# Layer 0's distances in four stacked products with the routing in its old order, and a second mixture that begins with 16 full tiles planned from 13 groups

## The chip, the cores and the metric

The kernel runs on one core of one Trainium2 chip. The metric is the device time of one execution in microseconds (us). Before the change three runs gave 1811.65, 1815.73 and 1817.96, median 1815.73. The engines are PE (TensorE, matrix products and transposes), DVE (VectorE), ACT (ScalarE), POOL (GpSimd) and SP (SyncE, which here issues DMAs).

## The reference, cut to what matters

64 graphs of 128 nodes with 128 features pass through four blocks, each added to `x` after a layer norm of its input:

```python
x = x + L0_gnn(layernorm(x), adj)    # conv over 17 taps, distances, messages, a GRU
x = x + L0_ffn(layernorm(x))         # mixture of 8 experts, top 2, gelu
x = x + L1_gnn(layernorm(x), adj)    # attention with edges as bias
x = x + L1_ffn(layernorm(x))         # rope attention, then mixture of 8 experts, top 2, silu
```

What the change touches in the first block is the distance between the nodes of one graph, in a space of three dimensions:

```python
s = x @ w_se.T + b_se                                  # (64, 128, 3)
sq = jnp.sum(s * s, axis=-1)
dist = sq[:, :, None] + sq[:, None, :] - 2.0 * jnp.einsum('bnd,bmd->bnm', s, s)
A = jnp.exp(-dist) * mask
```

and in the last block it touches the way in which rows reach the experts:

```python
x = x + y @ wo.T                                       # end of the rope attention
flat = rmsnorm(x, ln2_w).reshape(-1, C)
probs = softmax(flat @ router_w.T)
tp, ti = top_k(probs, 2); tp = tp / (tp.sum(-1, keepdims=True) + 1e-9)
out = sum over experts e of weights[:, e] * ((silu(flat @ w1[e].T) * (flat @ w3[e].T)) @ w2[e].T)
return x + out
```

## The kernel before, in words

The work is cut into NG = 16 groups of GB = 4 graphs, W = 512 node columns. Each stage is a block in which every engine has its own list of instructions, written out by hand in a Python `step(g, par)` per engine; semaphores tie the lists together, and an engine does its list strictly in order. `over_groups` unrolls the first and last steps and loops over the rest.

**Layer 0** (`layer0`, the block from L473). In step g PE does for group g the first convolution, the projection `w_se` to 3 rows (L602), transposes of the adjacency, products of the GRU gates, the messages (L615), then the distances: for each of four graphs three fp32 products with 3 rows, `s3` by `s3`, `half3` by `s3sq` and `s3sq` by `half3` (L621 to L623), twelve in all. They stand ahead of the second convolution, 17 taps of three products each (`mm3`, L116 to L118: high and low parts in fp32r). Between the taps stand pieces of the routing of group g-2: behind tap 2 `rows_in` (L237, transposes of the normalised rows), behind tap 5 `route_logits`, behind tap 14 `positions` (L254 to L260, where each row goes in its expert's list). ACT makes `s3` (Identity) and `s3sq` (Square) ahead of `h1_hi`. DVE has at the step's beginning `row_norm` of group g-2 (L326 to L335), then `gru_out` of g-1 (L308, L313), the statistics of the next group, `order_experts` (from L340) and `choose` of g-2, `place` (L375 to L381, ends in the slots `slot_i`), and then `half_lo` (L814), the low part of a piece of the second mixture's weights. POOL has `gru_diff` of g-1 (L388), `front` of g+1 (L872, L874), `send` of g-2 (L401, eight indirect DMAs, one for each graph and each of the two experts chosen), `shifted` of g+1 (L880) and `row_scale` of g-1 (L1216, the reciprocal square root that `row_norm` waits for).

The routing of the last groups of layer 0 runs inside the first tiles of the **first mixture** (`layer0`'s second block), whose first 16 tiles are planned after group 12 (`EARLY`, `EARLY_R`, `plan_early`). A tile is 512 rows of one expert; there are 39 (NTILE).

**Rope attention** (`rope_attention`, L1676). Its loops run over NG+3 steps, so that all sixteen groups are routed and sent in it: in step g ACT does `row_norm` (L2017) of group g-2 once all sends of group g-4 are in memory (the semaphore `sent` counts both halves together), PE `rows_in` (L1881), DVE `order_experts`, `choose` and, one step later, `place` (L2153 to L2172), POOL `row_scale` (L2277), elementwise work on the rotated heads (L2285, L2291) and `send` (L2301) in pieces of 1, 1, 4 and 2.

**Second mixture** (`layer1_ffn`, L2343), a block of its own with its own buffers. PE counts the rows of each expert (L2480), DVE plans all 39 tiles (L2575 to L2598), SP fetches rows (L2398) and four blocks of weights and goes on as buffers come free: XR = 8 tiles of rows, WR = 4 of weights, HR = 6 of split hidden values. A tile is three slices; each is a gate product, an up product and an output product, each a `mm3` on 512 columns. POOL stores the weighted rows with four indirect DMAs per tile (L2624). `residual` of group g is added in tile g+2. Behind the tiles the two halves of each row are fetched, added and written out.

## Time and profile before

| what | value |
|---|---|
| median of three runs | 1815.73 us |
| the profiled execution | 1816.75 us |
| its span | 1814.9 us |
| granted TensorE clock, mean over the span | 0.915 |
| busy: PE, DVE, ACT, POOL | 1563.9, 1345.4, 993.8, 864.4 us |
| DMA | 234.52 MB, mean 129 GB/s |
| instructions | 31895 |

### The profile page before, as it was taken

The numbers are of one execution on the slowest core, as the hardware profiler recorded it, in microseconds if no ns is written. First come the engines' busy times: TensorE is split into PE (matmuls) and PEld (weight loads), VectorE is DVE, ScalarE is ACT, GpSimd is POOL, SyncE is SP. The second block draws the span as 40 slices with busy tenths as digits, with TensorE's granted clock in tenths as the row PEclk, the third lists the DMA queues.
The fourth block names the chain that finished last, engine by engine and source line by source line (L and its number), as shares of the span: only waits on it lengthen the run. The fifth ranks groups of instructions, "written<-read, shape, count | busy, mean of one in ns | idle before, by whom it ended". The sixth has DMA issues, their size and how long they took to land. (4 is left out here: it accounts for less than half of the span.)

```text
span 1814.9 us, 31895 instructions
## 1 busy us (share of the span) xinstructions
PE 1563.9 (86%) x9012; PEld 1294.3 (71%) x9012; DVE 1345.4 (74%) x3674; ACT 993.8 (55%) x2202; POOL 864.4 (48%) x823
## 2 busy tenths in 40 slices
PE   5899999999959992899999995988888639999970
PEld 3677777777747881788888884877777538888860
DVE  3566767676669983888888875799898528877764
ACT  2333232323237884777777774877677326666650
POOL 1135454545433004766666304488777525555550
PEclk9999999999889995999999996999899569999995
DMA  7865555555238872333333201121112146676638
GB/s 206 248 160 150 121 150 119 148 121 148 58 130 254 289 262 76 64 60 59 58 58 58 48 17 35 27 63 53 50 51 64 35 175 230 229 237 234 237 109 278
DMA packets 143064, 234.52 MB, mean 129 GB/s; under 512 B 21142, under 2 KB 77210, under 8 KB 137830
## 3 DMA queue, kind: packets, MB, share of 16 engines
q1 hardware_dynamic: 113878, 198.21, 37.8%
q0 software_dynamic: 28928, 33.87, 7.7%
q10 hardware_dynamic: 144, 1.11, 0.2%
q8 instruction: 49, 0.80, 0.2%
q14 instruction: 65, 0.53, 0.1%
HBM read 126.62 MB, written 91.53 MB: 120 GB/s over the span
## 5 line engine op out<-in xcount | busy, mean ns | idle before, releaser
L2624 POOL DMA_INDIRECT halves<-f_yr,f_xr x156 | 153.1, 981 | 153.5 <-DVE f_yr L2562 114.8
L1463 ACT ACTIVATE a_probs<-a_scores,a_top 128x128 f32<-128x128 f32 x512 | 163.7, 392 | 77.8 <-DVE a_top L1563 76.2
L401 POOL DMA_INDIRECT rows<-g_row,g_slot_i x128 | 130.8, 1022 | 149.7 <-DVE g_slot_i L381 115.4
L1652 POOL DMA_INDIRECT x_sb<-results,slot_at x104 | 162.1, 1559 | 33.3 <-issue 25.0
L1559 DVE SCALAR_TENSOR_TENSOR a_scores<-a_adj,a_w_edge,a_bank 128x128 f32<-128x128 f32 x512 | 143.1, 341 | 33.7 <-PE a_bank L118 33.5
L2301 POOL DMA_INDIRECT rows<-a_row,a_slot_i x128 | 126.9, 991 | 53.3 <-issue 48.2
L1371 PEld LDWEIGHTS a_bank<-a_v_ones,a_probsT 128*128 128x128 f32 x1024 | 125.3, 193 | 0.1
L1371 PE MATMUL a_bank<-a_v_ones,a_probsT 128*128 128x17 f32 x1024 | 124.4, 254 | 0.0
L116 PE MATMUL g_bank<-g_h_hi,g_conv_hi 128*128 128x512 f32 x272 | 120.9, 444 | 0.0
L116 PE MATMUL a_bank<-a_k_blocks,a_q_hi 128*128 128x512 f32 x192 | 115.6, 602 | 0.0
L117 PE MATMUL g_bank<-g_h_lo,g_conv_hi 128*128 128x512 f32 x272 | 115.0, 423 | 0.0
L118 PE MATMUL g_bank<-g_h_hi,g_conv_lo 128*128 128x512 f32 x272 | 114.2, 420 | 0.0
L2551 DVE TENSOR_TENSOR f_work<-f_work,f_bank 128x512 f32<-128x512 f32 x117 | 80.4, 687 | 38.1 <-PE f_bank L118 38.1
L2513 ACT ACTIVATE f_h_hi<-f_work 128x512 fp32r<-128x512 f32 x117 | 74.0, 632 | 61.5 <-DVE f_work L2551 61.5
L2555 DVE TENSOR_TENSOR f_h_lo<-f_work,f_h_hi 128x512 fp32r<-128x512 f32 x117 | 81.2, 694 | 24.8 <-ACT f_h_hi L2513 18.2
L116 PE MATMUL f_bank<-f_xt_hi,f_wt 128*128 128x512 f32 x234 | 96.1, 411 | 3.1 <-DMA f_wt<-w_dram 3.1
L118 PE MATMUL f_bank<-f_xt_hi,f_wt 128*128 128x512 f32 x234 | 92.2, 394 | 0.0
L117 PE MATMUL f_bank<-f_xt_lo,f_wt 128*128 128x512 f32 x234 | 92.0, 393 | 0.0
L1563 DVE TENSOR_REDUCE a_top<-a_scores 128x4 f32<-128x512 f32 x128 | 87.8, 686 | 4.4
L2507 ACT ACTIVATE f_work<-f_bank 128x512 f32<-128x512 f32 x117 | 69.9, 598 | 34.8 <-PE f_bank L118 34.8
L1643 POOL DMA_INDIRECT a_fresh<-results,slot_at x24 | 23.5, 977 | 132.1 <-POOLq L95 125.4
L1996 ACT ACTIVATE a_probs<-a_bank,a_top 128x128 f32<-128x128 f32 x256 | 73.6, 385 | 18.6 <-DVE a_top L2190 18.5
(414 smaller groups left out, 4858.1 us busy)
## 6 DMA issues: line engine op xcount, KB each, us to landing
f_wt<-w_dram SPq DMA_DIRECT2D x39, 1152.0 KB, 7.6
rows<-vacant SPq DMA_DIRECT2D x128, 260.0 KB
f_xr<-rows SPq DMA_DIRECT2D x78, 260.0 KB, 4.1
f_wt<-w_dram SPq DMA_DIRECT2D x39, 513.5 KB, 5.0
results<-f_yr SPq DMA_DIRECT2D x39, 256.0 KB, 4.3
w_dram<-g_split SPq DMA_DIRECT2D x32, 288.0 KB, 2.5
a_k_blocks<-a_k_split SPq DMA_DIRECT2D x128, 64.0 KB
a_k_blocks<-a_k_split SPq DMA_DIRECT2D x64, 128.0 KB
```

Of the source, the lines that this page charges most:

```text
L116: t.matmul(out, w_hi, x_hi, start=start, stop=False)
L117: t.matmul(out, w_hi, x_lo, start=False, stop=False)
L118: return t.matmul(out, w_lo, x_hi, start=False, stop=stop)
L401: p.indirect_dma_start(rows, bass.IndirectOffsetOnAxis(ap=slot_i[:, par, k, b:b + 1], axis=0), row[:, par, b, k, :], None).then_inc(sent[p ...
L1371: i = t.matmul(p_o[b // 2][:, o:o + HD + 1], probsT[:, u % 2, bass.ts(h, N)], v_ones[:, par, b, head * VH // H, :], start=True, stop=True)
L1463: i = a.activation(probs[:, u % 2, bass.ts(h, N)], src[:, bass.ts(h, N)], ACT.Exp, bias=top[:, u % 2, h:h + 1])
L1559: i = v.scalar_tensor_tensor(scores[:, u % 2, bass.ts(h, N)], adj[:, par, b, :], w_edge[:, head:head + 1], p_s[u % 2][:, bass.ts(h, N)], A ...
L1563: v.tensor_reduce(top[:, u % 2, :], four(src[:, :]), AX.X, ALU.max, negate=True).then_inc(sg["top"], 1)
L1652: p.indirect_dma_start(x_sb[:, GB * g + b, :], None, io["results0"], bass.IndirectOffsetOnAxis(ap=c["slot_at"][:, at:at + 1], axis=0), com ...
L2301: p.indirect_dma_start(rows, bass.IndirectOffsetOnAxis(ap=slot_i[:, par, k, b:b + 1], axis=0), row[:, par, b, k, :], None).then_inc(sent[p ...
L2555: v.tensor_tensor(h_lo[:, u % HR, :], h[:, u % 4, :], f(h_hi[:, u % HR, :]), ALU.subtract).then_inc(sg["h_lo"], 1)
L2624: p.indirect_dma_start(halves, bass.IndirectOffsetOnAxis(ap=tile_row(n, b, D + 1, D + 2).bitcast(U32), axis=0), yr[:, n % YR, b, :], None, ...
```

## The change

Layer 0. The projection `w_se` is laid out three times (67 columns, at 0, 32 and 64), so that one product gives three copies of `s`. ACT writes them into one buffer of 67 rows with two sides: rows 0 to 2 hold `s` on both sides, rows 32 to 34 the squares on the left and -0.5 on the right, rows 64 to 66 -0.5 on the left and the squares on the right; all other rows are zero. One product per graph then gives what three gave. It stands behind tap 1 of the second convolution. The routing pieces on PE move from taps 2, 5 and 14 to 5, 8 and 15; on ACT and DVE the weights' halves move ahead; on POOL `row_scale` moves between the sixth and the seventh send.

```diff
+SQ_A, SQ_B, SK = 32, 64, 67
+                def distances(g):
+                    t.wait_ge(sg["s3"], g + 1)
+                    t.wait_ge(sg["s3sq"], rise(g, 1, 2))
...
+                    for b in range(GB):
+                        i = t.matmul(p_dist[:, bass.ts(b, N)], s_pair[:, 0, bass.ts(b, N)], s_pair[:, 1, bass.ts(b, N)],
+                                     start=True, stop=True)
+                    i.then_inc(sg["dist"], 1)
...
-                    t.matmul(p_s[0:3, :], w_se[:, :], xc[:, par, :], start=True, stop=True).then_inc(sg["s_out"], 1)
+                    t.matmul(p_s[0:SK, :], w_se[:, :], xc[:, par, :], start=True, stop=True).then_inc(sg["s_out"], 1)
...
-                    for b in range(GB):
-                        cols = bass.ts(b, N)
-                        t.matmul(p_dist[:, cols], s3[:, cols], s3[:, cols], start=True, stop=False)
-                        t.matmul(p_dist[:, cols], half3[:, cols], s3sq[:, cols], start=False, stop=False)
-                        i = t.matmul(p_dist[:, cols], s3sq[:, cols], half3[:, cols], start=False, stop=True)
-                    i.then_inc(sg["dist"], 1)
...
-                        if has(g - 2) and k == 2:
+                        if k == 1:
+                            distances(g)
+                        if has(g - 2) and k == 5:
                             rows_in(t, g - 2, par)
-                        if has(g - 2) and k == 5:
+                        if has(g - 2) and k == 8:
                             route_logits(t, g - 2)
-                        if has(g - 2) and k == 14:
+                        if has(g - 2) and k == 15:
                             positions(t, g - 2, par)
```

ACT (the two lines of `s3` and `s3sq` ahead of `h1_hi` go) and the weights' half, which on ACT moves from ahead of `cv_hi` to directly behind `ex`:

```diff
                     a.activation(h1_hi[:, :, PAD:PAD + N], four(h1[:, :]), ACT.Copy).then_inc(sg["h1_hi"], 1)
...
+                    a.activation(s_pair[0:3, :, :], p_s[0:3, :].unsqueeze(1).to_broadcast([3, 2, W]), ACT.Identity,
+                                 bias=b_se[0:3, :]).then_inc(sg["s3"], 1)
+                    a.activation(s_pair[SQ_A:SQ_A + 3, 0, :], p_s[SQ_A:SQ_A + 3, :], ACT.Square, bias=b_se[SQ_A:SQ_A + 3, :]).then_inc(sg["s3sq"], 1)
+                    a.activation(s_pair[SQ_B:SQ_B + 3, 1, :], p_s[SQ_B:SQ_B + 3, :], ACT.Square, bias=b_se[SQ_B:SQ_B + 3, :]).then_inc(sg["s3sq"], 1)
```

DVE does `half_lo` directly behind `front_norm`, ahead of the planning and `order_experts`, and no longer behind `place`. POOL:

```diff
                     if has(g - 2) and g < NG - 1:
-                        send(p, g - 2, par)
+                        send(p, g - 2, par, 0, 6)
+                    if has(g - 1):
+                        row_scale(p, g - 1)
+                    if has(g - 2) and g < NG - 1:
+                        send(p, g - 2, par, 6, 8)
                     if has(g + 1):
                         shifted(g + 1, 1 - par)
-                    if has(g - 1):
-                        row_scale(p, g - 1)
```

Layer 1. `rope_attention` and `layer1_ffn` become one function `layer1` with two blocks; the routing's buffers and semaphores belong to both. The rope loops end at step NG. The sends' semaphore is split by half:

```diff
             def row_norm(a, r, par):
...
-                    a.wait_ge(sent[par], parity(r, par, 16 * 2 * GB))
+                    a.wait_ge(sent[par][0], parity(r, par, 16 * GB))
...
             def row_twin(a, r, par):
                 a.wait_ge(sg["r_rows"], r + 1)
+                if has(r - 2):
+                    a.wait_ge(sent[par][1], parity(r, par, 16 * GB))
```

In rope step 15 (group 12 placed) PE counts, DVE plans the tiles 0 to 15 from the first 13 groups, full tiles only, and behind the loop it adds back and takes the statistics of group 15:

```diff
+        EARLY, EARLY_R = 16, NG - 4
...
+                    if isinstance(g, int) and g - 3 == EARLY_R:
+                        plan_early(v)
+                        owners(v, 6, 0, EARLY)
+                        addresses(v, 9, 0, EARLY, 0.0)
...
+                add_back(NG - 1)
+                v.wait_ge(sg["added"], NG)
+                row_stats(v, NG - 1)
```

In the mixture the pieces that are left stand between the slices u (three to a tile): on PE `positions` of group 14 at u = 2, `rows_in`, `route`, `positions` and `counts` of group 15 at 8, 11 and 14; on ACT its exponents at 2 and 13, `row_norm`, `row_in` and `row_twin` at 6 and 8; on DVE as follows, and on POOL the sends of 13 to 15 among the first stores:

```diff
+                    if u == 2:
+                        place(v, p_front, LAST - 1, 0)
+                    if u == 11:
+                        order_experts(v, p_front, LAST)
+                    if u == 12:
+                        choose(v, LAST, 1)
+                    if u == 14:
+                        counted(v, p_front, 2, 0.0)
+                        place(v, p_front, LAST, 1)
+                    if u == 16:
+                        plan_late(v, PLAN_A)
+                    if u == 17:
+                        owners(v, PLAN_A + 4, EARLY, NTILE)
+                    if u == 19:
+                        addresses(v, PLAN_A + 7, EARLY, NTILE, taken[:, 0:1])
+                    if k == 2 and EARLY <= n < EARLY + NG:
+                        residual(n - EARLY)
...
+            row_scale(p, LAST)
+            send(p, LAST - 2, 0, 8)
+            send(p, LAST - 1, 0, 8)
+            store(0)
+            store(1)
+            store(2)
+            send(p, LAST, 0, 4)
+            store(3)
+            send(p, LAST, 4, 8)
+            for n in range(4, NTILE):
+                store(n)
```

SP fetches tiles 0 to 15 as soon as the sends of the first 13 groups are in memory, and waits for all sends ahead of tile 16. XR goes from 8 to 7, HR from 6 to 4. `residual` of group g moves from tile g+2 to tile g+16.

## Rows read from the trace of the kernel before

**Rows 1.** Part 1 of the page: busy time, share of the span, instructions.

```profile
PE 1563.9 (86%) x9012; PEld 1294.3 (71%) x9012; DVE 1345.4 (74%) x3674; ACT 993.8 (55%) x2202; POOL 864.4 (48%) x823
```

**Rows 2.** Windows, layer 0: us, PE (x) PEld DVE ACT POOL, PEclk, DMA share, GB/s.

```profile
89.32:481.24 391.92, 380.64 (x1991) 302.99 (x1990) 272.38 (x808) 124.91 (x235) 183.13 (x203) 0.96 0.54 137
119.14:148.99 29.85, 28.23 (x154) 22.41 (x153) 21.12 (x63) 9.51 (x19) 14.61 (x17) 1.00 0.53 134
360.26:391.74 31.48, 31.09 (x154) 24.89 (x153) 21.11 (x63) 9.53 (x19) 14.42 (x17) 0.89 0.52 129
481.24:512.50 31.26, 29.88 (x147) 23.36 (x146) 19.87 (x62) 8.05 (x16) 8.60 (x12) 0.89 0.07 26
```

**Rows 3.** Timeline of PE, one step: start, us, line op, tiles, idle before.

```profile
122.26 0.48 PE L621 MATMUL g_bank<-g_s 3*128 3x128 f32 x2
...
125.13 0.50 PE L116 MATMUL g_bank<-g_h_hi,g_conv_hi 128*128 128x512 f32 x1
...
128.84 0.66 PE L237 MATMUL g_bank<-ident,g_row 128*128 128x128 f32 x4 [1.30 <-DVE g_row L335]
```

**Rows 4.** Timeline of POOL, the same step of layer 0.

```profile
121.17 1.05 POOL L880 TENSOR_TENSOR g_xcb<-g_xc,g_affine 128x512 f32<-128x512 f32 x1
...
123.55 1.67 POOL L1216 TENSOR_TENSOR g_r_rstd<-g_r_rstd,minus_half 128x8 f32<-128x8 f32 x1
125.20 1.28 POOL L388 TENSOR_TENSOR g_dx<-g_xc,g_nn 128x512 f32<-128x512 f32 x1
...
140.53 1.03 POOL L401 DMA_INDIRECT rows<-g_row,g_slot_i  x1 [7.44 <-DVE g_slot_i L381]
```

**Rows 5.** Timeline of DVE, the same step of layer 0.

```profile
128.70 0.68 DVE L308 SCALAR_TENSOR_TENSOR g_dx<-g_tz,g_dx 128x512 f32<-128x512 f32 x1
...
134.22 0.18 DVE L340 TENSOR_TENSOR g_logits<-g_bank,g_b_route 128x32 f32<-128x32 f32 x1
...
139.07 0.22 DVE L375 TENSOR_TENSOR g_at_hot<-g_one_hot,g_bank 128x64 f32<-128x64 f32 x1 [0.90 <-PE g_bank L260]
...
139.58 0.17 DVE L381 CAST g_slot_i<-g_slot_now 128x8 uint32<-128x8 f32 x1
```

**Rows 6.** Rope attention, one step: its window, then timelines of the engines.

```profile
1252.12:1271.37 19.25, 16.48 (x118) 13.48 (x117) 18.01 (x63) 14.77 (x41) 15.59 (x15) 1.00 0.21 55
...
1252.44 2.00 DVE L2161 SCALAR_TENSOR_TENSOR a_den<-a_total,a_ex 128x4 f32<-128x4 f32 x1
...
1253.15 1.26 POOL L2285 TENSOR_TENSOR a_rot<-a_rot_a,a_rot_b 128x512 f32<-128x512 f32 x1
...
1253.55 1.28 ACT L2017 ACTIVATE a_row<-x_sb,a_r_rstd 128x128 f32 x4 [2.66 <-DMA rows<-a_row,a_slot_i]
...
1255.87 1.02 POOL L2301 DMA_INDIRECT rows<-a_row,a_slot_i  x1 [1.47 <-issue]
```

**Rows 7.** Timelines at the stage boundaries and the second mixture's start.

```profile
521.80 0.75 DVE L298 TENSOR_SCALAR g_hn<-g_bank,g_affine 128x512 f32<-128x512 f32 x1 [11.43 <-PEq L473]
...
1095.11 0.88 DVE L139 BATCH_NORM_STATS2 a_stats<-x_sb 128x6 f32<-128x128 f32 x4 [1.48 <-PEq L95]
...
1440.02 0.16 DVE L2116 SCALAR_TENSOR_TENSOR a_r_rstd<-a_r_rstd,a_r_mv 128x4 f32<-128x4 f32 x1
...
1463.02 0.96 POOL L2301 DMA_INDIRECT rows<-a_row,a_slot_i  x1 [0.30 <-issue]
...
1474.02 0.35 SPq L2398 DMA_DIRECT2D f_xr<-rows  x1
...
1481.03 0.79 PE L116 MATMUL f_bank<-f_xt_hi,f_wt 128*128 128x512 f32 x1 [3.15 <-DMA f_wt<-w_dram]
```

**Rows 8.** Windows of the two mixtures: the first twice, then the second.

```profile
531.06:573.91 42.85, 38.98 (x204) 30.49 (x203) 38.89 (x106) 29.50 (x52) 23.25 (x25) 0.94 0.75 244
573.91:676.02 102.11, 102.11 (x560) 84.89 (x559) 95.62 (x178) 84.37 (x140) 0.00 (x0) 1.00 0.87 288
1489.78:1745.66 255.88, 255.88 (x1262) 207.82 (x1261) 202.85 (x304) 169.95 (x290) 137.20 (x140) 1.00 0.67 230
```

More of the change, by code:

```diff
@@ L1729, in rope_attention @@
         slot_now, slot_i = sb("slot_now", [128, 2, GB]), sb("slot_i", [128, 2, 2, GB], U32)
[L1731 removed]
+        plan = c["plan"]
+        count, full, tiles, ends = sb("count", [128, E]), sb("full", [128, E, 16]), sb("tiles", [128, E]), sb("ends", [128, E])
+        taken, reach, delta = sb("taken", [128, E + 1]), sb("reach", [128, E + 1]), sb("delta", [128, E])
+        past, past_end = sb("past", [128, NTILE, E]), sb("past_end", [128, NTILE, E])
+        owner, begin, expert = sb("owner", [128, NTILE]), sb("begin", [128, NTILE]), sb("expert", [128, NTILE])
+        w_at, x_at = sb("w_at", [128, NTILE], U32), sb("x_at", [128, NTILE], U32)
+        sg = {n: ctx.enter_context(nc.semaphore("l1_" + n)) for n in """weights zeroed_v zeroed_p hi split stats pairs squared mean_var
             spread rstd shift base xn xT xc xc_hi xc_lo proj proj_a proj_b rot q_hi q_lo k_hi k_lo kb v_out v s_out top exp
@@ new lines, in counts, with counted, share_out @@
+        def counts(t, p_r, r):
+            t.wait_ge(sg["r_seen"], r + 2)
+            t.matmul(p_r[:, 2 * GB * E:2 * GB * E + E], c["ones"][:, :], seen[:, (r + 1) % 2, :],
+                     start=True, stop=True).then_inc(sg["counts"], 1)
+        def counted(v, p_r, n, less):
+            v.wait_ge(sg["counts"], n)
+            v.tensor_scalar(count[:, :], p_r[:, 2 * GB * E:2 * GB * E + E], less, None, ALU.subtract).then_inc(sg["plan"], 1)
+        def share_out(v, at, compare):
+            v.wait_ge(sg["plan"], at)
+            v.tensor_tensor(full[:, :, :], along(count[:, :], [128, E, 16]),
+                            plan[:, P_STEP:P_STEP + 16].unsqueeze(1).to_broadcast([128, E, 16]), compare).then_inc(sg["plan"], 1)
+            v.wait_ge(sg["plan"], at + 1)
+            v.tensor_reduce(tiles[:, :], full[:, :, :], AX.X, ALU.add).then_inc(sg["plan"], 1)
+            v.wait_ge(sg["plan"], at + 2)
@@ new lines, in rows_in, with route @@
+        def rows_in(t, p_r, r, par):
+            t.wait_ge(sg["r_rows"], r + 1)
+            if has(r - 1):
+                t.wait_ge(sg["r_at_hot"], r)
+            for b in range(GB):
+                i = t.transpose(p_r[:, bass.ts(b, N)], row[:, par, b, 0, 0:D], c["ident"][:, :])
+            i.then_inc(sg["r_xT"], 1)
+        def route(t, p_r, r):
+            t.wait_ge(sg["r_xc"], r + 1)
+            if not has(r - 1):
+                t.wait_ge(sg["r_small"], 32)
+            for b in range(GB):
+                i = t.matmul(p_r[:, b * E:(b + 1) * E], r_xc[:, bass.ts(b, N)], w_route[:, :], start=True, stop=True)
+            i.then_inc(sg["r_logits_out"], 1)
@@ new lines, in row_norm, with row_in @@
+        def row_norm(a, r, par):
+            a.wait_ge(sg["r_rstd"], r + 1)
+            if has(r - 2):
+                a.wait_ge(sent[par][0], parity(r, par, 16 * GB))
+            for b in range(GB):
+                i = a.activation(row[:, par, b, 0, 0:D], graph(x2_sb, r, b), ACT.Copy, scale=r_rstd[:, b:b + 1])
+            i.then_inc(sg["r_rows"], 1)
+        def row_in(a, p_r, r):
+            a.wait_ge(sg["r_xT"], r + 1)
+            if has(r - 1):
+                a.wait_ge(sg["r_logits_out"], r)
+            a.activation(r_xc[:, :], p_r[:, :], ACT.Copy, scale=c["col"]("ln2")).then_inc(sg["r_xc"], 1)
@@ new lines, in row_twin, with row_exponent @@
+        def row_twin(a, r, par):
+            a.wait_ge(sg["r_rows"], r + 1)
+            if has(r - 2):
+                a.wait_ge(sent[par][1], parity(r, par, 16 * GB))
+            a.activation(row[:, par, :, 1, 0:D], row[:, par, :, 0, 0:D], ACT.Copy).then_inc(sg["r_twin"], 1)
+        def row_exponent(a, r):
+            a.wait_ge(sg["r_below"], r + 1)
+            if has(r - 1):
+                a.wait_ge(sg["r_gate"], r)
+            a.activation(ex[:, :, :], below[:, :, :], ACT.Exp).then_inc(sg["r_ex"], 1)
@@ new lines, in row_scale, with send @@
+        def row_scale(p, r):
+            p.wait_ge(sg["r_spread"], rise(r, 1, 2))
+            p.tensor_tensor(r_rstd[:, :], r_rstd[:, :], c["minus_half"][:, 0:GB], ALU.pow).then_inc(sg["r_rstd"], 1)
+        def send(p, r, lo, hi):
+            par = r % 2
+            p.wait_ge(sg["r_slot_i"], r + 1)
+            p.wait_ge(sg["r_gate"], r + 1)
+            p.wait_ge(sg["r_twin"], r + 1)
+            for n in range(lo, hi):
+                k, b = divmod(n, GB)
+                p.indirect_dma_start(rows, bass.IndirectOffsetOnAxis(ap=slot_i[:, par, k, b:b + 1], axis=0),
+                                     row[:, par, b, k, :], None).then_inc(sent[par][k], 16)
```

1622 lines of the change are left out of this document (812 added, 810 removed).

## The prediction

> **What bounds the kernel now.** I read the busy shares first. TensorE (PE) is busy 86% of the span, the next engine 74% [rows 1], so a microsecond taken from PE's stream is a microsecond of time wherever PE has no idle time, and elsewhere the loop that PE waits for decides. The change touches three stages: layer 0 (24 to 513 us), the rope attention (1095 to 1464) and the second mixture (1469 to 1815).
>
> Layer 0 by windows [rows 2]: thirteen steps, 89.32 to 481.24, take 391.92 us, 30.15 each. An undisturbed one takes 29.85 with PE busy 28.2; one with the granted clock at 0.89 takes 31.5. PE's timeline [rows 3] shows the twelve 3-row distance products from 122.26 to the convolution's first product at 125.13, 2.87 us or 0.24 each, and later a wait of 1.30 us in front of `rows_in` for the row that VectorE (DVE) normalises. Where that row comes from is in the timelines of GpSimd (POOL) and DVE [rows 4, 5]: eight sends, then `shifted`, then `row_scale` ending at 125.22, then DVE's `row_norm` up to 128.70, then PE; and the next group's slots (`slot_i`, end 139.75) release the next sends at 140.53. That is a ring through all three engines. It closes at about the pace of PE, so shortening PE alone would soon show the ring.
>
> Rope [rows 6]: in a step of 19.25 us POOL has 15.6 busy, and each of the eight sends has 0.30 of issue ahead of it, so POOL is nearly full; DVE is busy 18.0. ScalarE (ACT) stands 2.66 us in `row_norm` for the DMA of the last sends, and PE's `rows_in` waits behind it.
>
> Mixture: PE is without a gap, 255.88 us for 36 tiles, 7.11 each [rows 8]. It can't get faster, only begin earlier. DVE has the last group's statistics at 1440.18, but group 15's last sends go out after 1463, the first fetch is at 1474.02 and the first product at 1481.03 [rows 7].
>
> **Layer 0, distances.** Eight of twelve products go: 8 x 0.24 = 1.9 us of PE per group. The four with 67 rows stream the same columns; between the four 128-row transposes (0.66) and the old price of four (0.96) [rows 3], I take 0.96. `w_se` gives 67 columns instead of 3 for the same 512 streamed, taken at nothing. ACT pays more: `s_pair` is one pass of 1024 columns in place of one of 512, and one Square more, about 1.2 us; ACT is busy 125 of 392 us [rows 2], so it is hidden unless it delays tanh, hence `gru_diff`, which has about 1 us to spare behind the sends. With 0.5 to 1 us of delay there the sum loses 0.5 x 13 = 6; that is in the range.
>
> **Layer 0, routing order.** `row_scale` moves ahead of the last two sends, `shifted` behind them. From the end of `slot_i`, E: first send E+0.78 [rows 4, 5]; eight sends of 0.96 with 0.30 between them, the pair in [rows 7], 9.8; then shifted 1.05, row_scale 3.0 (121.17+1.05 to 125.22) and gru_diff 1.28, so `dx` is ready at E+15.9. The order changes nothing in this sum, but `row_scale` now ends at E+11.4, and row_norm's 3.48 (125.22 to 128.70) falls before `dx` instead of in front of `gru_out`. So the 1.30 at `rows_in` goes, helped by its move from tap 2 to 5. What is late next is DVE: from gru_out's start to the start of ordering 134.22-128.70 = 5.52, now `half_lo` ahead of it (0.7, from 512 columns at 0.68), ordering to slot_i 139.75-134.22 = 5.53 less the 0.90 that it waited for PE's positions, 4.63 [rows 5]. Together 15.9+5.5+0.7+4.6 = 26.7; with the waits between engines, 0.6 (two handovers at about 0.3), 27.3 a step. PE's own: 29.85-1.9-1.30 = 26.65, so PE now waits some 0.7 at `positions`, ahead of the last tap. Gain: 13 x (30.15-27.3) = 37.1, plus 1.9 in the step without routing, plus the last step (31.26 at clock 0.89 [rows 2], no sends) going to 26.65, 4.6. Sum 44. Bounds: only the products go, 14 x 1.9 = 26; PE alone decides, 13 x 3.5+6.5 = 52.
>
> The granted clock falls to its 1.2 GHz level within steps that show PE at 31.09 of 31.48 busy [rows 2], so not after idle time but in and behind the 3-row products. The Trainium skill (TensorE: Matmul & The Clock Gate, "Part 1: The HAM clock gate") has it the other way round: activity of PE releases the throttle and idleness brings it back. By that rule the change could cost clock, as PE idles more; by the row it should lose fewer falls. The rule makes a rival below; the sum goes by the row.
>
> **Rope.** Each half's sends now have their own semaphores, so ACT's row_norm waits for the first four sends of two groups before alone, which left some 5 us (four times 1.26) earlier. ACT's 2.66 goes. That doesn't give 2.66 a step, for POOL and DVE are next: POOL's 15.6 busy + eight times 0.30 is 18.0, with 1.47 idle before the first send [rows 6], which is the part that can go, and DVE's 18.0. Floor 18.0 to 18.6; I take 0.65 a step in twelve steps, 8 us; bounds 0 (DVE full) and 16 (the whole 1.3). Speaking against it: DVE's four-column L2161 took 2.00 us at 1252.44 [rows 6], an operation of the same form 0.16 at 1440.02 [rows 7], and it ends as POOL's 512-column L2285 (1253.15 to 1254.41) does. The Trainium skill (GPSIMD Engine Reference, "8. Key points") says that GpSimd shares its SBUF interfaces with VectorE and contends where DVE has two SBUF inputs; the row agrees. A denser POOL meets DVE as often, so by this rule the gain would be nearer 0 than 16.
>
> **Early start of the mixture.** Sends of 13 to 15 and the routing of 14 and 15 leave the path. Added before the boundary on DVE: plan, owners and addresses, about 19 small operations of 0.17, 3.3 us, of which 1.2 fit in the idle time of a step (19.25-18.01 [rows 6]): end at 1440.2+2.1 = 1442.3. A change of block costs 1.48 (end of edge attention to the first rope operation) or, at worst, 521.80-512.50 = 9 from layer 0's last step to the first mixture [rows 2, 7]. With 1.5: 1443.8; SP's wait and address load, estimated at 1.1, below that 1.48; fetch to product as before, 1481.03-1474.02 = 7.0: product at 1451.9, 29 us earlier. SP asks for all four weight blocks then, as before. What comes back: two groups' routing inside the first tiles. Its PE work is about 1.6 us; PE's waits (for ACT's row_norm behind two Silu, DVE's ordering queued between `gated` and `rest`, two switches of ACT's function tables between Silu and Exp) I put at 2.4. Upper bound from the first mixture, which does the like: nine tiles took 42.85, where 28 later ones took 102.11, 3.65 each [rows 8]: excess 42.85-32.8 = 10. Rows from tile 16 on wait for the last send. POOL owes 24 sends (24 x 1.26 = 30 us); those of group 15 follow its slots, placed in the fifth tile, about 1452+5 x 7.11 = 1488, and are out by 1505 with the stores between; tile 16's rows are asked for when tile 9 is done, about 1452+10 x 7.11 = 1523. Stores need 5.1 of a tile's 7.11, so their backlog goes. Fewer buffers (8 to 7 rows, 6 to 4 halves) cost nothing, as rows come 4 tiles ahead. Gain 29-4 = 25, bounds 12 and 29. The tiles stay 39 and the combining behind them is untouched.
>
> **Sum.** 44+8+25 = 77. The profiled execution took 1816.75 (span 1814.9 and 1.85 around it), 1.0 above the median 1815.73: 1816.75-77 = 1740, against the median 1739.
>
> **Rivals.**
> - Only the products count in layer 0: the new place of row_scale or ACT's longer `s_pair` costs what it saves. For it: DVE's queue is strict, and a late tanh delays everything behind; against: row_norm has 4.5 us of room. Layer 0 gives 26: 1757.
> - The early start is swallowed: boundary of 9 in place of 1.5 and an excess of 10 in place of 4: 25-13.5 = 12: 1752. For it: both happened at the first mixture; against: its boundary also had layer 0's last sends.
> - All loosens: layer 0 at 52, rope 16, mixture 29: 97 less: 1719.
> - Slower: PE now waits before the last tap in each step, and the granted clock answers by its lower level for half of each step (the page's rule above). A stretch bound by PE alone loses half its time at 1.2 GHz: 14 steps x 15 us x 0.5 = 105, so 1845. It decides from 77/0.5 = 154 us at the low level more than now; by the clock mean of 0.96, thirteen steps have about 0.04 x 392 x 2 = 31. Against it: PE had 1.6 idle in the undisturbed step with clock 1.00 [rows 2].
> - It doesn't do what it says: tile 16's fetch is held by the sends, or the loops tie as before: within 5 us of no change.
>
> **How the numbers follow.** Forecast 0.50 (own range 1726 to 1750), products only 0.20, swallowed 0.15, all loosens 0.09, slower 0.04, nothing 0.02. 0.3%, what can be told from no change, is 5.4 us. Faster 0.94, same 0.02, slower 0.04. The range 1710 to 1774 reaches past both near rivals and leaves out the last two and the far end of two others.
>
> **What would show it.** Layer 0: steps near 27.3, no wait at `rows_in`, a wait under 1 us at `positions`, clock above 0.96. Rope: steps near 18.6, ACT's 2.66 gone. Mixture: first product near 1452 less 52, and nine first tiles some 4 us over 9 x 7.11. The prediction is wrong if the steps of layer 0 stay above 28.5, if rope doesn't move and the start loses its 9, or if the clock's mean in layer 0 is below 0.85.

## The result: 0.964 of the time before, and the profile after

The changed kernel takes 1750.14 us (four runs, 1748.86 to 1752.31) against 1816.83 for the kernel before (1811.65 to 1817.96, four runs with those shown above). The ratio is 0.964, with a 95% interval of 0.9617 to 0.9662: by the medians 67 us less, where 77 were forecast (1739; the range was 1710 to 1774). The profiled execution has a span of 1747.2.

The page of the changed kernel, parts 1 and 2: busy time, then the granted clock and the DMA share in 40 slices.

```profile
span 1747.2 us, 31423 instructions
## 1 busy us (share of the span) xinstructions
PE 1507.4 (86%) x8757; PEld 1245.5 (71%) x8757; DVE 1343.5 (77%) x3696; ACT 1022.0 (58%) x2222; POOL 866.6 (50%) x823
...
PEclk9899999999989986999999996999999689999995
DMA  7786565564078852333333201122212176766639
```

PE has 56.5 us less to do than in [rows 1], 40.6 of them in thirteen steps of layer 0 (380.64 to 340.06, [rows 2] and the windows below). Its idle time fell by 11 us, from 251 to 240, and its share of the span is still 86%.

Windows of the changed kernel: thirteen steps of layer 0, one of them, one rope step, and tiles 0, 2 and 5 of the second mixture with a steady one. The columns are those of [rows 2].

```profile
93.20:444.52 351.32, 340.06 (x1783) 270.40 (x1782) 264.88 (x808) 142.59 (x248) 181.80 (x202) 1.00 0.60 152
308.76:335.88 27.12, 26.16 (x139) 20.76 (x138) 20.18 (x63) 11.05 (x20) 14.48 (x17) 1.00 0.59 149
1211.54:1230.79 19.25, 16.94 (x119) 13.84 (x119) 17.89 (x64) 14.81 (x42) 15.61 (x14) 1.00 0.21 55
1396.56:1405.40 8.84, 3.84 (x11) 2.75 (x12) 0.75 (x1) 2.57 (x3) 5.76 (x6) 0.50 0.97 362
1412.03:1420.66 8.63, 7.43 (x36) 5.70 (x35) 6.14 (x16) 6.75 (x12) 5.38 (x6) 1.00 0.56 165
1436.57:1448.76 12.19, 9.29 (x43) 7.15 (x42) 8.88 (x30) 7.44 (x12) 4.76 (x5) 0.86 0.62 210
1448.76:1455.93 7.17, 7.17 (x36) 5.79 (x35) 6.23 (x16) 4.32 (x8) 5.52 (x6) 1.00 0.52 153
```

The first line answers to 391.92 us in [rows 2]: 27.02 a step in place of 30.15, and the granted clock has a mean of 1.00 where it was 0.96. The third answers to the window in [rows 6]: 19.25 in both. The last answers to 7.11 in [rows 8].

How the difference in span, 67.7 us, builds up, from the starts of the same instruction in both traces (for a tile, the first transpose of its rows):

| point | before | after | earlier by |
|---|---|---|---|
| first tile of the first mixture | 525.57 | 483.66 | 41.9 |
| its last tile | 676.33 | 633.62 | 42.7 |
| `rows_in` of group 14, rope | 1430.07 | 1382.51 | 47.6 |
| tile 0 of the second mixture | 1476.77 | 1396.56 | 80.2 |
| its last tile | 1745.66 | 1678.60 | 67.1 |
| end of the span | 1814.9 | 1747.2 | 67.7 |

So layer 0 gave 41.9, the rope stage 4.9, the earlier start 32.6, and the mixture's tiles took 13.1 back. Of the rope's 4.9 next to nothing belongs to the change: in the trace of before one step had a granted clock of 0.64 and took 23.9 us, 4.65 more than its like, and in that of after none did. Two windows of the kernel before show the step and its neighbour.

```profile
1274.00:1293.50 19.50, 16.54 (x119) 13.89 (x119) 18.60 (x65) 14.91 (x43) 15.58 (x14) 1.00 0.20 54
1293.50:1317.40 23.90, 23.90 (x118) 21.26 (x119) 17.39 (x64) 15.91 (x46) 15.90 (x14) 0.64 0.17 44
```

Steps of 20.7 to 23.9 stand in the rope stage of ten of the fourteen traces of this study, one to three in a trace and not always at the same place. Each of them is one execution, so how often the kernel before has such a step isn't known.

Timelines of the changed kernel in the steps of layer 0: first PE's instructions that had a gap ahead of them and its distance products and transposes, then DVE's wait.

```profile
177.81 1.16 PE L602 MATMUL g_bank<-g_s_pair 67*128 67x128 f32 x8
181.64 0.60 PE L238 MATMUL g_bank<-ident,g_row 128*128 128x128 f32 x4
190.80 0.19 PE L255 MATMUL g_bank<-g_mask,before 128*128 128x32 bf16 x1 [0.59 <-DVE g_mask L351]
195.44 0.47 PE L117 MATMUL g_bank<-g_cv_hi,g_small_hi 128*128 128x512 f32 x1 [0.39 <-DVE g_cv_lo L832]
...
181.94 0.69 DVE L309 SCALAR_TENSOR_TENSOR g_dx<-g_tz,g_dx 128x512 f32<-128x512 f32 x1 [2.46 <-POOL g_dx L389]
```

`rows_in` (L238) has no gap any more where [rows 3] had 1.30, and PE waits 0.59 at `positions` (L255) instead. DVE waits 2.46 for POOL's `gru_diff`. That is the ring of the prediction, closing at 27.1; that it is what sets the pace is tried below, by making it longer (pool_old) and shorter (ring_short).

### The profile page after: what moved, and what is told of

Read it like the earlier page. It is cut to its first block and busy times, and to the rows that moved or that the text cites. A ratio compares the mean times of both kernels' runs of the same rounds, so it can differ in the third digit from the quotient of the medians.

```text
span 1747.2 us, 31423 instructions
## 1 busy us (share of the span) xinstructions
PE 1507.4 (86%) x8757; PEld 1245.5 (71%) x8757; DVE 1343.5 (77%) x3696; ACT 1022.0 (58%) x2222; POOL 866.6 (50%) x823
## 3 DMA queue, kind: packets, MB, share of 16 engines
q10 hardware_dynamic: 144, 1.11, 0.2%
## 5 line engine op out<-in xcount | busy, mean ns | idle before, releaser
L1944 POOL DMA_INDIRECT rows<-l_row,l_slot_i x128 | 126.4, 988 | 62.5 <-issue 61.3
L117 PE MATMUL g_bank<-g_h_hi,g_conv_hi 128*128 128x512 f32 x272 | 114.1, 420 | 0.1
L2671 DVE TENSOR_TENSOR f_work<-f_work,l_bank 128x512 f32<-128x512 f32 x117 | 80.4, 687 | 40.5 <-PE l_bank L119 36.9
L118 PE MATMUL g_bank<-g_h_lo,g_conv_hi 128*128 128x512 f32 x272 | 108.3, 398 | 0.0
L119 PE MATMUL g_bank<-g_h_hi,g_conv_lo 128*128 128x512 f32 x272 | 108.1, 397 | 0.0
L117 PE MATMUL l_bank<-f_xt_hi,f_wt 128*128 128x512 f32 x234 | 97.4, 416 | 5.0 <-DMA f_wt<-w_dram 5.0
L119 PE MATMUL l_bank<-f_xt_hi,f_wt 128*128 128x512 f32 x234 | 93.5, 399 | 0.0
L118 PE MATMUL l_bank<-f_xt_lo,f_wt 128*128 128x512 f32 x234 | 93.5, 399 | 0.0
L2616 ACT ACTIVATE f_work<-l_bank 128x512 f32<-128x512 f32 x117 | 69.9, 597 | 36.0 <-PE l_bank L119 35.7
L2188 ACT ACTIVATE a_probs<-l_bank,a_top 128x128 f32<-128x128 f32 x256 | 73.2, 374 | 20.3 <-DVE a_top L2291 20.0
L1483 ACT ACTIVATE a_probsT<-a_bank 128x512 f32<-128x512 f32 x128 | 74.7, 584 | 9.2 <-PE a_bank L1371 8.6
```

The costliest lines, as they stand in the source:

```text
L117: t.matmul(out, w_hi, x_hi, start=start, stop=False)
L118: t.matmul(out, w_hi, x_lo, start=False, stop=False)
L119: return t.matmul(out, w_lo, x_hi, start=False, stop=stop)
L1944: p.indirect_dma_start(rows, bass.IndirectOffsetOnAxis(ap=slot_i[:, par, k, b:b + 1], axis=0), row[:, par, b, k, :], None).then_inc(sent[p ...
```

## The experiments

Each kernel was timed beside the kernel before; medians of one line come from the same chip. The changed kernel's ratio of 0.964 (0.9617 to 0.9662) is what the others are set against; it comes from another set of runs, so times are compared by their ratios, and differences within the intervals say nothing.

| kernel | edit | median | before | ratio (95%) |
|---|---|---|---|---|
| l0_only | layer 0's part alone | 1770.12 | 1811.11 | 0.9767 (0.9751 to 0.9783) |
| l0_stack | of it, the stacked products alone | 1838.69 | 1811.11 | 1.0155 (1.0118 to 1.0191) |
| l0_order | of it, the order alone | 1796.80 | 1811.11 | 0.9913 (0.9897 to 0.9930) |
| l1_only | layer 1's part alone | 1790.30 | 1811.11 | 0.9882 (0.9866 to 0.9899) |
| pool_old | changed kernel, POOL's old order | 1778.82 | 1812.50 | 0.9815 (0.9788 to 0.9843) |
| ring_short | changed kernel, ring shortened | 1744.60 | 1812.50 | 0.9612 (0.9582 to 0.9642) |
| scale_first | changed kernel, rope's POOL order | 1747.78 | 1812.50 | 0.9645 (0.9619 to 0.9671) |
| no_table | changed kernel, Silu for Exp | 1747.53 | 1812.50 | 0.9628 (0.9599 to 0.9657) |
| weights_first | changed kernel, first weights alone | 1752.66 | 1811.90 | 0.9672 (0.9621 to 0.9724) |
| exp_plan | changed kernel, exponents and plan moved | 1747.76 | 1811.90 | 0.9655 (0.9606 to 0.9704) |
| buffers | kernel before, fewer buffers | 1813.94 | 1811.90 | 1.0026 (1.0002 to 1.0049) |
| best | see below | 1740.20 | 1811.07 | 0.9606 (0.9589 to 0.9624) |

### The two layers apart

l0_only is the kernel before with the hunks of `layer0` (and the weights laid out thrice), l1_only the kernel before with the rest.

> Layer 0's part alone (stacked distances, routing order), rope attention and second mixture as before. If the parts add up, the first mixture starts 42 us earlier as in the changed kernel and the whole takes about 1816.8 - 42 = 1775. Rival: the two layers share something (granted clock, buffers), and the time is more than 5 us off that.

> Only layer 1's part (one function, early plan, split semaphores, fewer buffers), layer 0 as before. If the parts add up: 67.7 - 42 = about 25 us gain, 1792. The rope steps stay at 19.25 and the second mixture's tiles at 7.17 instead of 7.11, as in the changed kernel.

Measured: 41.0 us less and 20.8 less; 0.9767 x 0.9882 = 0.965, the changed kernel's 0.964. The parts add up, and the stages of l0_only and l1_only repeat what they did in the changed kernel (steps 27.1; tiles 7.17). The 4 us between 20.8 and the expected 25 fit the rope step at low clock in the trace before, which was counted into the 25 and isn't a gain.

### Stacking and order apart

l0_stack has the four products of 67 rows behind tap 1, with ACT's operations for them, and leaves everything else in the old order:

```diff
-                        if has(g - 2) and k == 5:
+                        if has(g - 2) and k == 2:
                             rows_in(t, g - 2, par)
...
-                        send(p, g - 2, par, 0, 6)
-                    if has(g - 1):
-                        row_scale(p, g - 1)
...
+                        send(p, g - 2, par)
                     if has(g + 1):
                         shifted(g + 1, 1 - par)
+                    if has(g - 1):
+                        row_scale(p, g - 1)
```

(against l0_only; `route_logits`, `positions` and the weights' halves likewise). l0_order has the new order and the twelve old products.

> Only the stacking of layer 0's distances (products behind tap 1, ACT's s_pair), with routing taps 2, 5, 14, the weights' halves and POOL's order as before. Ring theory: the ring through the sends, row_scale, row_norm and DVE's ordering is 28.4 to 29 us long, so PE's 1.9 us per step come only in part: step 28.8, clock falls gone, gain about 15 us. Rival, PE bounds: step 27.9, gain 28 to 32 us, and the order adds the rest.

> Only layer 0's order (taps 5, 8, 15; halves of the weights earlier; row_scale between the sixth and seventh send), distances as twelve products. Ring theory: PE is then the bound with 29.85 - 1.30 = 28.5 us a step and keeps its clock falls: step 28.8, gain about 17 us. Rival: the order alone gives nothing since PE's products stand ahead of everything: gain under 5 us.

Measured: l0_stack is 28 us slower than the kernel before, where 15 faster was expected and the clock's falls gone; l0_order is 14 faster, near the expected 17; both together are 41 faster. The pair is worth 54 us more than its parts, which neither expectation saw. Windows of l0_stack, two steps and all thirteen:

```profile
182.99:214.06 31.07, 27.54 (x138) 22.03 (x137) 21.65 (x63) 10.89 (x20) 14.34 (x17) 0.95 0.54 134
245.03:278.91 33.88, 30.38 (x139) 24.33 (x138) 21.73 (x63) 10.89 (x20) 14.35 (x17) 0.85 0.48 121
92.98:504.24 411.26, 367.07 (x1783) 293.33 (x1782) 280.82 (x808) 142.52 (x248) 181.34 (x202) 0.92 0.52 129
```

Timelines of l0_stack in the first of these steps: PE's gap, then DVE's waits and the slots.

```profile
192.44 1.11 PE L238 MATMUL g_bank<-ident,g_row 128*128 128x128 f32 x4 [2.57 <-DVE g_row L336]
...
188.96 1.97 DVE L327 TENSOR_SCALAR g_row<-x_sb,g_r_mv,g_r_rstd 128x128 f32 x4 [1.90 <-POOL g_r_rstd L1227]
...
204.15 0.22 DVE L376 TENSOR_TENSOR g_at_hot<-g_one_hot,g_bank 128x64 f32<-128x64 f32 x1 [2.38 <-PE g_bank L261]
204.66 0.17 DVE L382 CAST g_slot_i<-g_slot_now 128x8 uint32<-128x8 f32 x1
```

PE, with some 1.9 us less to do, comes to `rows_in` behind tap 2 earlier, and waits 2.57 for the row where it waited 1.30 in [rows 3]. (It also waits 0.57 for `h_lo` ahead of the first tap, where the twelve products stood before.) The ring of the old order runs through PE's taps: slots, eight sends, row_scale, row_norm, `rows_in`, twelve taps, `positions`, slots. Behind the wait PE is slower: the four transposes of `rows_in` take 1.11 us against 0.66 in [rows 3], and from them to `at_hot` it is 204.15-192.44 = 11.7 us against 139.07-128.84 = 10.2 in [rows 3, 5]. DVE waits there for PE (2.38), so the ring gets longer by what the low clock costs, the next row comes later, and PE waits again: 31 to 34 us a step, at a granted clock of 0.92 over the thirteen. The granted clock fell once in each of the last twelve of these steps, each time within 1 us of the end of the wait at `rows_in`; the first step has no such wait, no fall, and takes 27.37. So here an idle PE lost its clock. In that direction the Trainium skill (TensorE: Matmul & The Clock Gate, "Part 1: The HAM clock gate") has it too: idleness brings the throttle back. In the changed kernel waits of 0.59 and 0.39 cost no clock (1.00 in all thirteen steps).

The other kind of fall is seen in l0_order, whose steps take 28.4 or, where the granted clock falls, 29.9 us, at a mean clock of 0.97 with PE at 374.4 of 379.1 busy. One fall of l0_order, by PE's last 3-row product ahead of it and two windows of 3.2 and 3.4 us:

```profile
153.11 0.38 PE L623 MATMUL g_bank<-g_half,g_s3sq 3*128 3x128 f32 x2
...
151.20:154.40 3.20, 3.20 (x25) 2.95 (x24) 3.17 (x7) 1.50 (x3) 2.87 (x3) 1.00 0.82 158
154.40:157.80 3.40, 3.40 (x9) 2.67 (x9) 3.33 (x4) 0.30 (x1) 1.34 (x2) 0.50 0.03 11
```

All seven falls within l0_order's thirteen steps, and all eight in the kernel before's, begin during these products or within 1.5 us of their end, with no gap of PE ahead. With the same order and the stacked products (l0_only) the mean is 1.00. So falls without idle time go with the twelve 3-row products, as the prediction took it. Whether it is their three rows, their number or their place ahead of the taps isn't shown, for l0_only differs in all three.

### POOL's order alone

pool_old puts `row_scale` last again in the changed kernel's layer 0.

> The changed kernel, but in layer 0 POOL does row_scale last again, behind all eight sends and shifted. Ring theory: row_norm again ends 18.4 us behind the slots, ahead of gru_out on DVE, so the ring is 18.4+5.5+0.7+4.6 = 29.2 us by DVE, or about 28.5 by PE's taps; steps near 29, some 24 us slower than the changed kernel, 1775. Rival: the taps 5, 8, 15 alone carry the order's gain and the step stays near 27.1, time within 3 us of 1750.

Measured 0.9815, 32 us above the changed kernel's ratio in place of 24. The thirteen steps take 377.7 us against 351.3, 29.05 each as the ring theory had it, and PE stands 18.1 us at `rows_in` in ten of them. The first takes 26.3 and seven take 28.3 to 29.1; the five of 30.3 to 30.5 are those in which the granted clock fell, each time at a wait of 2.2 to 2.3 at `rows_in`. Against l0_stack's steps (31.0 and 33.9) the later taps and the earlier halves are worth some 3 us; the place of one operation on POOL, 3 us with its small ones, is worth the 1.3 to 3.4 down to 27.1, of which some 2 are the lost clock.

### The ring shortened

```diff
                         gru_diff(p, g - 1, 1 - par)
+                        shifted(g, par)
                     if has(g + 1):
                         front(g + 1)
+                    if has(g - 3):
+                        send(p, g - 3, 1 - par, 6, 8)
                     if has(g - 2) and g < NG - 1:
                         send(p, g - 2, par, 0, 6)
                     if has(g - 1):
                         row_scale(p, g - 1)
-                    if has(g - 2) and g < NG - 1:
-                        send(p, g - 2, par, 6, 8)
-                    if has(g + 1):
-                        shifted(g + 1, 1 - par)
```

> The changed kernel, but in layer 0 POOL does shifted and the last two sends of a group behind gru_diff, in idle time, so 1.05+2.5 us leave the ring sends - row_scale - gru_diff - DVE - slots. Ring theory: PE's own work of 26.16 plus its 0.39 at cv_lo becomes the bound, steps near 26.5, 13 x 0.6 = 7 to 8 us faster than the changed kernel, 1742. Rival: DVE's own queue binds, steps stay 27.1 and PE keeps its 0.59 at positions.

Measured: steps of 26.35 and 26.40, PE's own work and its 0.39 at `cv_lo`, which is the only wait left to it in them. The bound moved as the ring theory said. The thirteen steps gave 8.4 us in its trace and the step ahead of them took 2.3 back. In time it is 0.9612 (0.9582 to 0.9642) against 0.9617 to 0.9662; these intervals overlap, so the steps show the gain and the time alone doesn't.

### Rope: the wait that took the place

Timelines of the changed kernel in a rope step: POOL's last send of a group, row_scale and the next gap, then ACT.

```profile
1227.20 0.97 POOL L1944 DMA_INDIRECT rows<-l_row,l_slot_i  x1 [0.30 <-issue]
1228.18 1.05 POOL L1934 TENSOR_TENSOR l_r_rstd<-l_r_rstd,minus_half 128x4 f32<-128x4 f32 x1
1229.21 1.26 POOL L2393 TENSOR_TENSOR a_rot<-a_rot_a,a_rot_b 128x512 f32<-128x512 f32 x1
1231.94 1.02 POOL L1944 DMA_INDIRECT rows<-l_row,l_slot_i  x1 [1.47 <-issue]
...
1229.46 1.28 ACT L1844 ACTIVATE l_row<-x_sb,l_r_rstd 128x128 f32 x4 [2.06 <-POOL l_r_rstd L1934]
```

ACT no longer waits for the DMA ([rows 6]: 2.66) but for `row_scale`, which is queued on POOL behind two sends: 2.06, and the step got no shorter. scale_first puts `row_scale` ahead of those sends.

```diff
+                    if has(g - 2):
+                        row_scale(p, g - 2)
                     if has(g - 4):
                         send(p, g - 4, 6, 8)
-                    if has(g - 2):
-                        row_scale(p, g - 2)
```

> The changed kernel, but in the rope attention POOL does row_scale ahead of the two left sends of the group before. In the changed kernel ACT's wait of 2.66 for the DMA has turned into one of 2.0 for r_rstd behind those two sends. If that wait binds the step, it goes from 19.25 to about 18.5 and the time falls by 8 us. Rival: POOL (18.0 with its issue time) and DVE (18.0) are full, the wait only moves to somewhere else and the step stays above 19.

Measured 0.9645, no difference; its undisturbed steps still take 19.2, as the rival had it. The waits of scale_first over 200 us of rope, by engine and line (us in total, times, the longest):

```profile
POOL rows L1944 <- issue: 26.0, 84, 1.5
PEld l_bank L2054 <- issue: 15.9, 18, 1.8
ACT a_probs L2188 <- DVE a_top L2291: 15.0, 17, 1.3
PE l_bank L2054 <- POOL a_q_lo L2399: 11.7, 9, 1.6
...
POOL l_r_rstd L1934 <- DVE l_r_rstd L1873: 8.8, 11, 1.1
```

ACT's wait for `r_rstd` fell to 0.57, and PE now waits 11.7 us for `a_q_lo`, which POOL makes later. POOL itself has 9 us less idle time ahead of its sends than in the changed kernel (26.0 in place of 35.0 in as many us), but in its new place `row_scale` comes before DVE has its input, and POOL stands 8.8 us for it. So what one order gives the other takes. In the changed kernel POOL hardly waits for another engine: its step is 15.6 busy, 3.3 in eight gaps for which the profile shows no releaser, and 0.3 for DVE, 19.2 in all. There the step is as long as POOL's list. Whether a place between the two would be shorter wasn't tried.

### The mixture's first tiles

no_table keeps ACT on Silu for the two exponents; this leaves out the softmax of groups 14 and 15.

> The changed kernel with Silu in place of Exp for the gates of groups 14 and 15 in the second mixture, so that ACT's four table loads (1.28 each) between tiles 0 and 5 don't happen; this leaves the softmax of those two groups out. PE stood 1.20 and 2.90 us for ACT's f_yt there and then had its clock at the lower level. Theory: these loads are what made tiles 2 and 5 long (8.63 and 12.19 against 7.17): 4.1 us of waits and some 2.5 of lower clock, so 6 us faster than the changed kernel. Rival: the length comes from the routing's own work on PE, DVE and ACT, and under 3 us go.

Timelines of the changed kernel at tile 5: PE's wait for ACT, then ACT's instructions ahead of it, with the two loads of its function tables (`ACT_TABLE_LOAD`):

```profile
1445.09 1.07 PE L2576 MATMUL l_bank<-ident,f_yt 128*128 128x128 f32 x4 [2.90 <-ACT f_yt L2628]
...
1440.59 1.28 ACT L1863 ACT_TABLE_LOAD   x1
1441.88 0.23 ACT L1863 ACTIVATE l_ex<-l_below 128x36 f32<-128x36 f32 x1
1442.02 0.61 ACT L2622 ACTIVATE f_h_hi<-f_work 128x512 fp32r<-128x512 f32 x1
1442.65 1.28 ACT L2616 ACT_TABLE_LOAD   x1
1443.95 0.60 ACT L2616 ACTIVATE f_work<-l_bank 128x512 f32<-128x512 f32 x1
1444.44 0.59 ACT L2628 ACTIVATE f_yt<-l_bank 128x512 f32<-128x512 f32 x1
```

Measured: tile 2 took 7.18 in place of 8.63 and tile 5 took 8.97 in place of 12.19, 4.7 us, as far as the theory went. (The low clock stood behind tile 5's wait of 2.90 alone: its window has 0.86, that of tile 2 with its wait of 1.20 has 1.00.) But tile 1 took 7.19 in place of 6.63 and tile 11 took 8.34 in place of 7.17, where PE waited for weights, so from tile 0 to the last tile it is 278.4 against 282.0. The ratio of 0.9628 is inside the changed kernel's interval. So the loads explain the two tiles; that the whole gets shorter without them isn't shown.

exp_plan gets to the same place with nothing left out: group 14's exponents at the end of ACT's rope block, group 15's at u = 14 behind `tile_out`, the rest of `place` at u = 15, and the early plan one step later.

```diff
+                over_steps(a, step)
+                row_exponent(a, NG - 2)
...
-                    if u == 2:
-                        row_exponent(a, LAST - 1)
...
-                    if u == 13:
+                    if u == 14:
                         row_exponent(a, LAST)
```

> The changed kernel with two moves at the start of the second mixture. The plan of the 16 early tiles goes from the end of rope step 15 on DVE into step 16 ahead of order_experts, where DVE stood 4.64 us for PE's logits; the exponents of group 14 move to ACT's end of the rope block, and those of group 15 behind tile_out at u = 14, with the rest of place on DVE at u = 15. Theory: first product 3 us earlier, tile 2 back near 7.2 (1.4 less), tile 5 some 2 to 3 shorter: 6 to 7 us faster than the changed kernel, ratio to before about 0.960. Rival: the tiles' length is the routing's own and only the 3 us at the start come, ratio 0.962.

Measured: tiles 2 and 5 at 7.17 and 8.96, but tile 6 at 8.79 and tiles 10 and 11 at 8.26 and 8.98, and from tile 0 to the last 281.6. The plan's move gave nothing: from `rows_in` of group 14 to tile 0 it is 13.9 us here, 14.05 in the changed kernel and 13.9 in l1_only, and from group 13's to group 14's it is 18.9 here and 18.6 in l1_only. The plan takes DVE 3.1 us (1374.10 to 1377.20 in the changed kernel), and behind it DVE has this wait:

```profile
1386.31 0.19 DVE L1878 COPY l_logits<-l_bank 128x32 f32<-128x32 f32 x1 [4.64 <-PE l_bank L1819]
```

In exp_plan the plan fills that wait and leaves 1.00 of it; in neither place does it delay what follows. The ratio, 0.9655 (0.9606 to 0.9704), can't be told from 0.964.

weights_first lets SP issue the second block of weights only when the first has landed.

> The changed kernel, but SP issues the second block of weights of the second mixture only when the first has landed. In the changed kernel the first block takes 7.7 us from issue to PE's first product while the following blocks and rows are moved beside it, and PE waits 5.0 for it. If they share bandwidth the first block lands some 3 us earlier and the end comes 3 us earlier (1747). Rival: the blocks behind it then come late and tile 1 or 2 waits; nothing is won.

Nothing is won, as in the rival. SP's timeline of weights_first:

```profile
1399.47 0.35 SPq L2496 DMA_DIRECT2D f_wt<-w_dram  x1
1401.78 0.33 SPq L2488 DMA_DIRECT2D f_xr<-rows  x1
1407.41 0.33 SPq L2496 DMA_DIRECT2D f_wt<-w_dram  x1
```

The first product starts at 1406.73, 7.3 us after the first block was issued, with the rows of two tiles beside it, against 7.7 in the changed kernel, with three more blocks and their rows beside it. So keeping the other blocks away gave 0.5 us. In the kernel before, with three more blocks beside it as well, it took 5.85 (1475.18 to 1481.03). What differs there is that POOL's last send had gone out at 1463, while in both others POOL issues seven sends in these 7 to 8 us. That points to the sends; no run takes them away.

buffers changes one line of the kernel before, `XR, WR, HR, YR, CR = 8, 4, 6, 3, 4` to `7, 4, 4, 3, 4`.

> The kernel before with the second mixture's row buffers 8 to 7 and split hidden buffers 6 to 4 alone. In the changed kernel every steady tile takes 7.17 to 7.19 where it took 7.11, with PE without a gap in both and each 512-column product 0.233 us behind the last where it was 0.229. If the smaller buffers do that, the tile is 7.17 here too and the whole 2 to 3 us slower than before. Rival: it comes from the merged block or the order of its work, and the tile stays 7.11.

Measured: 7.17 in all tiles from tile 2 on, and 1.0026 (1.0002 to 1.0049). The theory holds, against the prediction, which put the fewer buffers at nothing. The steady tiles show it; the whole time is only just clear of no change.

### A faster version

best is the changed kernel with the ring shortened, the exponents moved as in exp_plan, and the buffers back at 8 and 6.

> The changed kernel with what the runs so far point to: POOL's shifted and last two sends behind gru_diff in layer 0 (steps 26.4 in place of 27.1, 9 us), the exponents of groups 14 and 15 away from PE's way (tiles 2 and 5), and the second mixture's buffers back at 8 rows and 6 hidden (tiles 7.11 in place of 7.17: 2.5 us; and the stalls of 1 to 3 us for weights behind POOL's late stores at tiles 10 and 11 gone, since SP's fetch of rows then waits for one store less). Theory: 0.964 less 9 + 2.5 + 5 = 16 us, about 0.955. Rival: tiles 2 and 5 only give back what later tiles lose, 0.958.

0.9606 (0.9589 to 0.9624), 1740.2 us: 71 us below the kernel before, and below the changed kernel's 0.964, the intervals sharing only 0.9617 to 0.9624. The steps are 26.4 and the steady tiles 7.11, as expected. What it lacks to 0.955 lies mostly in the tiles: tile 6 takes 8.79, and tiles 10 and 11 take 7.89 and 9.15, with waits of PE for weights (2.3 us in two waits behind the first product's). Waits of best, SP's queue from 1395 to 1490:

```profile
SPq L2491 <- DMA halves<-f_yr,f_xr: 52.1, 8, 9.4
SPq L2499 <- PE l_bank L119: 13.5, 2, 8.4
```

SP issues weights and rows in one order; it stands 52.1 us for POOL's stores of earlier tiles, ahead of a fetch of rows, with the weights queued behind it. It does so in the first 100 us of the mixture in the changed kernel (48.4) and in the kernel before (52.4) too, where no weights are late. So why they are late at tiles 10 and 11 of best, exp_plan and no_table stays open; no run was made for it.

## Why the prediction was right, and where not

**Layer 0, forecast 44, measured 41.9 in the trace and 41.0 in the time of l0_only.** The working held. Thirteen steps gave 40.6 (forecast 37.1), at 27.02 in place of 27.3, with PE's 0.59 at `positions` where 0.7 was forecast, and its own work 26.16 where it was 26.65. The last step to the first mixture gave 5.2 (4.6). The step without routing was mis-sized: forecast 1.9 shorter, it is 3.4 longer (31.55), and 31.3 to 33.9 in every kernel with stacked products, with either order, while l0_order has 28.2. DVE and ACT wait there for the DMA of the expert weights (ACT up to 6.2 us, before 3.9), and PE then waits 5.6 us for `cv_lo` where it waited 1.8. A shorter PE step only meets that DMA sooner; why it becomes longer than before stays open. ACT's two additions cost 1.36 us a step (124.91 to 142.59 in thirteen) where 1.2 was put, and were hidden, as forecast.

**The rival "only the products count" was put too mildly.** It gave 26 us for the case in which the order doesn't pay. l0_stack shows that without the order the products cost 28. The rival that ended slower had the right mechanism, a wait of PE in each step that lowers the clock, but put it at the wrong place. It came at `rows_in` in the old order, not at `positions` in the new one. With waits of 0.6 the clock stayed.

**Rope, forecast 8, measured 0.** The step that failed is "with 1.47 idle before the first send [rows 6], which is the part that can go". ACT's wait did go and came back as one for row_scale; the 1.47 is in the trace of after unchanged. POOL's gaps ahead of its eight sends sum to 3.3 (the 1.47 is one of the eight, and two more are 0.17 and 0.18, where the prediction took eight of 0.30 and the 1.47 besides), so its list is 15.6 + 3.3 + 0.3 = 19.2 us, the whole step. What makes the 1.47 isn't shown. The lower bound of 0 was the right end. The sentence of the Trainium skill (GPSIMD Engine Reference, "8. Key points") on the SBUF interfaces that GpSimd shares with VectorE pointed there too, but no run separates that cause from POOL's list being full.

**Early start, forecast 29, measured 30.8 for the first product** (1481.03 to 1402.67, less the 47.6 of the stages ahead). The boundary cost no 9, and the near hit is partly luck, for three errors cancel but for 1.6. The plan, put at 2.1 on the way, cost nothing: DVE has the last statistics at 1392.56, which is 1440.18 less the 47.6. From there to the fetch it took 1.2 us where 1.5 and 1.1 were put. From fetch to product it took 8.9 in place of 7.0, with POOL's sends beside it.

**What the tiles give back, forecast 4 with a bound of 10, measured 13.1 from tile 0's transposes, or 11.3 from the first product.** The 1.9 between them is the longer fetch, counted above. With the rope's 8 this is the term that was most mis-sized. By tile, against 7.11 (tiles 0 and 1 against those of the kernel before, 6.98 and 6.03): 1.9, 0.6, 1.5, 0.5, 1.2, 5.1, and 2.3 to 2.5 over the 32 others. The 1.9 of tile 0 is the fetch. The last is the fewer buffers (buffers), which the prediction put at nothing. About 4.7 are the switches of ACT's tables and the low clock behind them (no_table), where 2.4 was put for all of PE's waits. The rest, some 4, stands in the tiles that hold the routing; it wasn't taken apart.

The sum 41.9+0+30.8-11.3, 4.9 for the rope stage with its step at low clock, and 0.8 and 0.6 in the first mixture and behind the last tile give the 67.7 of the two spans. The 4.9 is luck: no term of the prediction stands for it. The rival "early start swallowed" is half true: its excess of 10 nearly came (8.9 in the first six tiles, without the fetch), its boundary of 9 didn't.

## What to carry to other kernels

Where several engines close a ring at about the pace of the bound engine, taking work from that engine alone can make the kernel slower: it then waits in each step, loses its clock, and lengthens the ring by what the low clock costs. Shorten the ring first (here one small operation moved ahead of two sends), then the work; and ask of a removed wait what is queued behind the next releaser, for here a DMA wait of 2.66 became one of 2.06 for an operation at the end of a full queue. Count what an early start puts between the tiles, table switches and smaller buffers among it, as it took 11 of 31 us.

## What the runs showed of the hardware

- Each 512-column product of the second mixture follows the last at 0.233 us in the changed kernel and 0.229 before, PE without a gap in both; buffers, which alters only the number and so the places of the mixture's row and hidden buffers, has the same longer tile (7.17 against 7.11). Which property of the places does it wasn't tried.
- The granted clock fell in two ways. One was at waits of PE of some 2.6 us, one in each of twelve steps (l0_stack, mean 0.92). In pool_old five of seven waits of 2.2 to 2.3 had a fall, and none of the shorter ones. The other was within gapless stretches, at the twelve 3-row products (l0_order, 0.97; with four 67-row products behind tap 1, 1.00).
- From the issue of a block of weights of 1152 KB to the first product it took 7.3 us with POOL's sends and the rows of two tiles beside it (weights_first), 7.7 with three more blocks as well (the changed kernel), and 5.85 with the three blocks and no sends (the kernel before).
